# Q and K parts kept per batch in DRAM, and the loads of a batch's stacks merged from 24 to 12

### What does this kernel compute?

```python
h = _layernorm(x, ln1_w, ln1_b)
h = causal_depthwise_conv(h, conv_w)            # 3 taps
q, k, v = jnp.split(h @ attn_w, 3, axis=-1)     # each reshaped to (B, T, 16 heads, 8)
q = q * cos + _rotate_half(q) * sin
k = k * cos + _rotate_half(k) * sin
scores = jnp.einsum('bqhd,bkhd->bhqk', q, k) / jnp.sqrt(8.)
p = jax.nn.softmax(jnp.where(causal, scores, -1e30), axis=-1)
y = jnp.einsum('bhqk,bkhd->bqhd', p, v).reshape(B, T, C)
x = x + y @ proj_w
x = x + moe(layernorm(x))                       # 4 experts, each token goes to one
```

### Which lines change?

The Q and K parts lie in DRAM as (Q or K, batch, part, channel, token) instead of (Q or K, part, channel, all tokens), and the channels are ordered (half, dimension, head) instead of (head, dimension) by permuting the columns of the weights and the rotation table on the host. The eight heads of one dimension are then one run of 4 KB for each partition of a stack. K's three, two and one parts are each loaded by one DMA, and a part of Q that is needed several times is read by one DMA that repeats its source. A batch has 12 loads instead of 24, of the same bytes; each chunk is stored by four DMAs instead of two, in runs of 512 bytes instead of 1 KB.

```diff
--- before.py
+++ after.py
@@ -154,7 +154,7 @@
                  w_router, w_up, w_down, ident_in, rope_in, mask_in, pick_in, before_in, block_in, code_in, out):
     x_tiles = x_in.rearrange("(n p) c -> p n c", p=P)
 
-    qk_dram = nc.dram_tensor("qk_parts", [2, 3, P, TOK], BF16, kind="Internal").ap()
+    qk_dram = nc.dram_tensor("qk_parts", [2, B, 3, P, T], BF16, kind="Internal").ap()
 
 
     sorted_in, sorted_res = ([nc.dram_tensor(f"{name}{g}", [GB * P, w], F32, kind="Internal").ap()
@@ -312,8 +312,8 @@
         s_rem, s_lo = signal("s_rem", 2), signal("s_lo", 2)
         s_tap = signal("s_tap")
         s_v = signal("s_v")
-        s_st = Lanes([sem(f"s_st{u}") for u in range(2)], 32)
-        s_ldst = Lanes([sem(f"s_ldst{u}") for u in range(LANES)], 16 * 24)
+        s_st = Lanes([sem(f"s_st{u}") for u in range(2)], 64)
+        s_ldst = Lanes([sem(f"s_ldst{u}") for u in range(LANES)], 16 * 12)
         s_mrow = Lanes([sem(f"s_mrow{u}") for u in range(LANES)], 64)
         s_S = signal("s_S", NS)
         s_max = signal("s_max", NS)
@@ -380,8 +380,9 @@
 
                 for n in range(2):
                     sp.wait_ge(s_lo.sem, s_lo.done(c, n + 1))
-                    sp.dma_start(qk_dram[n, :, :, ds(c * CH, CH)].rearrange("a p t -> p a t"),
-                                 kq[:, u, n, :, :]).then_inc(s_st.sems[u], 16)
+                    for k in range(SPC):
+                        sp.dma_start(qk_dram[n, c * SPC + k, :, :, :].rearrange("a p t -> p a t"),
+                                     kq[:, u, n, :, k * T:(k + 1) * T]).then_inc(s_st.sems[u], 16)
 
 
             sp.wait_ge(prep_pool, 3)
@@ -393,14 +394,16 @@
 
                 if not isinstance(b, int) or b >= LANES:
                     sp.wait_ge(s_ST.sem, s_ST.done(b - LANES))
-                for n, (dst, split) in enumerate(((QS, Q_PART), (KS, K_PART))):
-                    for k, part in enumerate(split):
-                        for r in range(2):
-                            sp.dma_start(
-                                dst[HALF * r + D * k:HALF * r + D * (k + 1), u, :, :],
-                                qk_dram[n, part, HALF * r:HALF * (r + 1), ds(b * T, T)]
-                                .rearrange("(h d) t -> d h t", d=D),
-                            ).then_inc(s_ldst.sems[u], 16)
+                for r in range(2):
+                    first = HALF * r
+                    for k, count in ((0, 3), (3, 2), (5, 1)):
+                        rows = slice(first + D * k, first + D * (k + count))
+                        parts = qk_dram[1, ds(b, 1), 0:count, HALF * r:HALF * (r + 1), :]
+                        sp.dma_start(KS[rows, u, :, :], parts.rearrange("o a (d h) t -> (o a) d (h t)", h=HP))\
+                          .then_inc(s_ldst.sems[u], 16)
+                        part = qk_dram[0, ds(b, 1), Q_PART[k], HALF * r:HALF * (r + 1), :]
+                        sp.dma_start(QS[rows, u, :, :], part.rearrange("o (d h) t -> o d (h t)", h=HP)
+                                     .to_broadcast([count, D, HP * T])).then_inc(s_ldst.sems[u], 16)
 
             def first_stacks(c, u, turn):
 
@@ -1403,6 +1406,7 @@
 
     turned = np.arange(C).reshape(H, 2, D // 2)[:, ::-1].reshape(-1)
     wq, wk, wv = (g[F + "attn_w"][:, k * C:(k + 1) * C] for k in range(3))
+    by_dim = np.arange(C).reshape(2, HP, D).transpose(0, 2, 1).reshape(-1)
     columns = [g["L0_attn_w_norm"], g["L0_attn_lambda_log"], g[L1 + "time_mix_k"], g[L1 + "time_mix_v"],
                g[L1 + "time_mix_r"], g[L1 + "time_decay"], g[L1 + "time_first"], g[L1 + "ln_w"], g[L1 + "ln_b"],
                g[F + "ln1_w"], g[F + "ln1_b"], g[F + "ln2_w"], g[F + "ln2_b"],
@@ -1412,7 +1416,7 @@
     angle = np.arange(T, dtype=np.float32)[:, None] * freq[None, :]
     angle = np.concatenate([angle, angle], 1).T
     sign = np.where(np.arange(D) < D // 2, -1.0, 1.0)[:, None]
-    rope = np.stack([np.tile(np.cos(angle), (H, 1)), np.tile(np.sin(angle) * sign, (H, 1))], 1).astype(np.float32)
+    rope = np.stack([np.tile(np.cos(angle), (H, 1)), np.tile(np.sin(angle) * sign, (H, 1))], 1).astype(np.float32)[by_dim]
     q, k = np.arange(P)[:, None], np.arange(P)[None, :]
     before = (q < k).astype(np.float32)
     mask = np.stack([np.where(k > q, -1e30, 0.0), np.where(q > k, -1e30, 0.0)], 1).astype(np.float32)
@@ -1422,7 +1426,7 @@
         "w_in": g["L0_attn_W_in"], "w_out": g["L0_attn_W_out"], "w_ffn": g["L0_ffn_weight"].T,
         "disha2": np.concatenate([g["L0_ffn_disha"], g["L0_ffn_disha"]], 0),
         "w_kvr": np.concatenate([g[L1 + "Wk"].T, g[L1 + "Wv"].T, g[L1 + "Wr"].T], 1), "w_o": g[L1 + "Wo"].T,
-        "w_qk": np.concatenate([wq, wq[:, turned], wk, wk[:, turned]], 1), "w_v": wv, "w_proj": g[F + "proj_w"],
+        "w_qk": np.concatenate([w[:, order[by_dim]] for w in (wq, wk) for order in (np.arange(C), turned)], 1), "w_v": wv, "w_proj": g[F + "proj_w"],
         "w_router": g[F + "router_w"], "w_up": g[F + "expert_wv"].transpose(1, 0, 2).reshape(C, E * 2 * FF),
         "w_down": g[F + "expert_proj"].reshape(E, FB, P, C).transpose(2, 0, 1, 3).reshape(P, E * FF),
         "ident": np.eye(P, dtype=np.float32), "rope": rope, "mask": mask,
```

### What does the profiler show before the change?

One profiled execution on the slowest core, in us unless ns is written; L12 is line 12 of the kernel. 1 busy time (PEld: TensorE's weight loads), 2 busy tenths in 40 slices (PEclk: granted clock), 3 DMA queues, 4 the chain that ended last, 5 costly groups with the idle time before them and its releaser, 6 DMA issues.

```text
span 747.5 us, 13050 instructions
## 1 busy us (share of the span) xinstructions
PE 542.2 (73%) x3770; PEld 313.3 (42%) x3787; DVE 427.1 (57%) x1149; ACT 300.8 (40%) x489; POOL 309.3 (41%) x352
## 2 busy tenths in 40 slices
PE   1766255756586459988989888987826599869993
PEld 1433254423343223444434444436724366546662
DVE  6676788899575377666757777723672122212221
ACT  1655025732154240445545554581312144424441
POOL 1343503543177360334334343452057677732222
PEclk9898577988789765699989999996655799979998
DMA  7000600000024440021221222003012222121110
GB/s 199 0 0 1 268 1 0 1 1 0 0 93 123 136 141 16 20 65 53 60 64 49 65 61 62 26 14 158 0 33 63 82 75 83 59 61 52 53 43 6
DMA packets 57000, 42.81 MB, mean 57 GB/s; under 512 B 7919, under 2 KB 54386, under 8 KB 56192
## 3 DMA queue, kind: packets, MB, share of 16 engines
q1 hardware_dynamic: 51104, 34.40, 15.3%
q0 software_dynamic: 3264, 6.32, 2.4%
q10 hardware_dynamic: 2592, 1.61, 0.8%
HBM read 24.44 MB, written 17.99 MB: 57 GB/s over the span
## 4 chain that ended last, share of the span: by engine, by line
PE 30%; issue 19%; SPq 19%; POOL 12%; DVE 11%; ACT 4%; DMA 2%; DVEq 1%; POOLq 0%; ACTq 0%
SPq L399 15%; PE ps L1354 9%; PE ps L1370 4%; PE ps L1208 4%; SPq L426 3%; PE ps L1142 3%; POOL sorted_in L565 2%; POOL sorted_res L565 2%; PE ps L1260 2%; POOL XR L524 2%; ACT stack_k L765 2%; PE ps L1228 2%; DVE mix L927 2%; PE ps L1129 2%; DVE xs L853 2%
## 5 line engine op out<-in xcount | busy, mean ns | idle before, releaser
L995 DVE TENSOR_REDUCE M<-ps 128x2 f32<-128x512 f32 (+1 forms) x192 | 126.3, 685 | 56.5 <-PE ps L1208 54.7
L735 ACT ACTIVATE Pt<-ps 128x1024 f32<-128x1024 f32 x96 | 98.0, 1024 | 113.6 <-PE ps L1216 113.6
L549 POOL TENSOR_SCALAR_AFFINE_SELECT Pt<-Pt 128x512 f32<-128x512 f32 (+1 forms) x96 | 75.5, 787 | 143.9 <-ACT Pt L735 143.9
L1208 PE MATMUL ps<-stack_k,stack_q 48*128 48x256 bf16 (+1 forms) x512 | 83.5, 270 | 17.0 <-DMA stack_q<-hp 14.7
L1098 DVE TENSOR_TENSOR gv<-tr,ps 128x512 f32<-128x512 f32 x38 | 26.2, 688 | 115.8 <-ACT tr L771 115.8
L1354 PE MATMUL ps<-stack_q,stack_k 128*128 x152 | 80.6, 655 | 10.1 <-ACT stack_k L765 10.0
L1216 PE MATMUL ps<-stack_q,stack_k 50*128 50x128 bf16 (+1 forms) x512 | 74.2, 256 | 0.0
L1129 PE MATMUL ps<-ident,xs 128*128 128x128 f32 x128 | 24.6, 325 | 61.9 <-DVE xs L853 57.3
L1260 PE MATMUL ps<-Pt,Vx 128*32 128x128 f32 (+1 forms) x1024 | 64.5, 348 | 4.2 <-ACT xs L726 3.2
L594 POOL DMA_INDIRECT out<-stack_k x38 | 37.5, 987 | 67.3 <-DVE stack_k L1107 61.9
L1177 PE MATMUL ps<-ga,W_qk 128*128 128x512 f32 x64 | 41.9, 815 | 31.2 <-DVE mix L964 27.2
(11 more groups left out here) (152 smaller groups left out, 1053.7 us busy)
## 6 DMA issues: line engine op xcount, KB each, us to landing
qk_parts<-Y SPq DMA_DIRECT2D x16, 384.0 KB, 2.9
stack_q<-qk_parts SPq DMA_DIRECT2D x192, 32.0 KB
stack_k<-qk_parts SPq DMA_DIRECT2D x192, 32.0 KB
sorted_res<-stack_q SPq DMA_DIRECT2D x2, 1225.5 KB, 9.2
stack_k<-sorted_res SPq DMA_DIRECT2D x38, 64.5 KB, 1.9
sorted_in<-stack_q SPq DMA_DIRECT2D x2, 1216.0 KB, 6.8
stack_k<-sorted_in SPq DMA_DIRECT2D x38, 64.0 KB, 2.0
X<-in_x SPq DMA_DIRECT2D x8, 256.0 KB, 6.0
```

The source lines that it names most:

```text
L549: pool.affine_select(part, part, pattern=[[0, 2 * nh], [1, P]], compare_op=ALU.is_ge, fill=zero, base=0, channel_multiplier=-1).then_inc(s ...
L735: nc.scalar.activation(Pt[:, (NG * u + g) % PTS, :].rearrange("p (k n) -> p k n", k=2), ps[:, 2 + 2 * (g % 2):4 + 2 * (g % 2), :], ACT.Exp ...
L995: dve.tensor_reduce(to, src, AX_X, ALU.max).then_inc(s_max.sem, 1)
L1208: return pe.matmul(bank[:, k * w:(k + 1) * w], QS[rows, lane, pair, q], KS[rows, lane, pair, 0:w], start=False, stop=True, skip_group_chec ...
```

### What were the times without the change?

| | before |
|---|---|
| median of 3 runs | 746.97 us (742.35 to 750.32) |
| profiled execution | 749.26 us, span 747.5 us |
| TensorE matmul (PE) busy | 542.2 us (73%) |
| VectorE (DVE) busy | 427.1 us (57%) |
| GpSimd (POOL) busy | 309.3 us (41%) |
| ScalarE (ACT) busy | 300.8 us (40%) |
| main DMA queue | 51104 packets, 34.40 MB, 15.3% of 16 engines |
| line 399 (stack loads) on SyncE's queue, in the chain that ended last | 15% of the span |

### Faster or slower?

The edit cost 1.9% of the run time.

The changed kernel took 765.79 us (752.94 to 773.49, median of 15 runs) where the kernel before took 744.82 us (740.21 to 751.04, 15 runs): slower by 1.9%, ratio 1.0192 with a 95% interval of 1.0145 to 1.0239. Ten of the changed kernel's 15 runs, the profiled one of 769.38 us among them, are slow (over 1.5% above its fastest), and the ratio compares the other five, 752.94 to 763.36 us, with the kernel before. The forecast was 721 us.

A forecast was written before the change was run, and what follows sets the result against it. The prediction took SyncE's issuing queue, not bytes, to bound stage D and the attention loop: 747 less 12 (loop) less 15 (stage D) plus 2 (stores) gives 722 us; it predicted 721 us, between 706 and 740 us.

The forecast's parts named there:

- Two stretches hang on the queue of SyncE, not on bytes: Load issuing holds stage D, where ScalarE waited 18.3 us, and the attention loop, where TensorE waited 13.7 us.
- The price of an issue: On SyncE's queue a merged load keeps the old 0.35 to 0.40 us, about 5 us a batch.
- milder rival: Merged loads issue at 0.64 us: nearly all loop gain stays, little of stage D's, about 732 us; no own chance.
- The loop: Attention loop: steps fall from 13.0 to perhaps 12.2 us, held by TensorE, giving 12 us back over some eleven steps.
- Stage D: First four batches' loads ahead of later chunks' stores: 17 us of issues go, 15 us of ScalarE's wait come back.
- The stores: In stage D, four issues per chunk instead of two, with runs half as long, cost 1 or 2 us.
- The strongest way to the other side: A new load costs 0.9 us to issue or land: no stage D gain, about 752 us; chance of over 1% slower 0.04.
- The clock: A denser TensorE may be granted less clock; no size or chance of its own was given.

### Why was the prediction wrong?

**The main cause.** The change made the kernel slower because its merged loads used few of the DMA engines. The source of a merged load runs over 3 or 2 products outermost. While such loads were issued, 0.22 of 16 DMA engines were busy, 3.5 engines, and moved 79 GB/s, so the 786 thousand bytes of a batch (24 x 32 KB) took 10.0 us against 7.5 us of issuing, and the loads piled up. The small transfers behind them paid: two stores took 2.7 to 2.9 us to issue instead of about 0.4 and one landed 7.3 us after its issue instead of 3.3, so that ScalarE waited 29.1 us for its buffers (29.3 in a second trace) instead of 18.3 and the stretch from the first load to the first mask of the attention was 10 us longer; rows of maxima landed 3.4 to 4.7 us after their issue instead of 1.8. With only the order of the rows turned, so that the source runs over 8 dimensions outermost, with the same twelve loads, the same bytes, the same runs of 4 KB and the same 7.5 us of issuing, the kernel took 725.05 us instead of 765.79, 3% less than the kernel before. With only the loads of three products turned it took 735.98 us, and 11.0 of the 13.5 us of stage D came back. How many engines a load used follows from the packets of the main queue, if a load has one small packet for each of its engines: with all rows turned there are 704 more than in the changed kernel, which is 64 x (8 - 3) for its loads of three and 64 x (8 - 2) for those of two; with the threes turned there are 320 more, 64 x (8 - 3).

The Trainium skill, "DMA: Bandwidth & Descriptors", section "Why a DMA increments its semaphore by 16 and not by 1", states that a DMA runs on the largest number of engines, up to 16, that divides the slowest dimension (not of size 1) of both source and destination, and that from SyncE's queue these are the lowest-numbered ones. By that rule the merged loads run on 3 and 2 engines and the turned ones on 8, and engine 0 has 272 KB of a batch; at the figure of about 27 GiB/s an engine (the same page of the Trainium skill, section "Specifications") that is an estimate of 9.6 us a batch. The traces agree: the packets fit 3, 2 and 8 engines, and a batch took 10.0 us. The 3.5 engines busy on average are more than the 2.8 that an even pace over these shares would give (768 KB over 272 KB, an estimate).

**"Two stretches hang on the queue of SyncE, not on bytes": right of the kernel before, and the step that failed for the one after.** The prediction took it that transfers would stay free because the bytes stayed the same, and its sum had no term for them. In the kernel before, the 94 GB/s of the loads were only the pace of their issues (33 issued, 31 moved in 11 us), so the transfers there did not hold anything. After the merge the same bytes took 10.0 us a batch against 7.5 us of issuing, because the loads ran on fewer engines. Equal bytes are not an equal time to move them: that is the step that failed, and it turned a gain of 3%, which the same loads gave with their rows turned, into a loss of 1.9%.

**The price of an issue: mis-sized.** The prediction kept the old price of 0.35 to 0.40 us a load, about 5 us a batch. Its milder rival, 0.64 us a load with little gain in stage D, 732 us in all, was nearer to the kernel with its rows turned, which took 725.05 us. A merged load took 0.62 to 0.94 us, a batch 7.5 us in stage D and 8.9 us in the loop. This alone didn't make the kernel slower: it was the same in the kernel with the rows turned, which was 3% faster than before.

**The loop: the mechanism right, the condition not met.** The prediction had steps of 12.2 us, held by TensorE, and 12 us back over eleven steps. (Its 13.0 us for a step of the kernel before is one step; the eleven took 13.52 on average. From 13.0 to 12.2 us would be 8.8 us, from 13.52 it is 14.5.) With the rows turned the steps took 12.25 us, TensorE waited 0.3 us for rows of maxima instead of 13.7, and the eleven steps gave back 14.0 us. In the changed kernel they took 13.7 and 14.3 us in two traces, since the rows landed behind the loads.

**Stage D: mis-sized even without the pile-up.** The prediction had 15 us back, out of 17 us of issues that would go; at its own 5 us a batch it would have been 14 us (34 less 20). With the rows turned it was 3.4 us (52.5 to 49.1 us), since two batches of loads still take 15 us of the queue ahead of a chunk's stores. In the changed kernel 10 us were lost.

**The stores: 1 or 2 us expected, none found.** With the stores alone changed the kernel took 744.89 us, ratio 0.9985 (0.9949 to 1.0022).

**The strongest way to the other side: the right kind, given too little weight.** It named a load that costs more than twice as much "to issue or to land" and put 752 us on it, but worked out only the issuing, at 0.9 us a load. The landing was the part that came true; an issue cost 0.62 us on average in stage D and 0.74 in the loop, gaps included. That the kernel got slower than before was given a chance of 0.04.

**The clock: not as feared.** The prediction named a denser TensorE being granted less clock. It went the other way in these traces: in the loop the granted clock was 1.00 with steps of 12.25 us (310 to 453 us), 0.95 before with steps of 13.52, and 0.93 in the changed kernel with steps of 13.70. Over the whole execution TensorE was busy 554.1 us in the changed kernel and 531.9 with the rows turned, for the same 3786 matmul records, at mean clocks of 0.824 and 0.856. So a part of the longer busy time is clock; whether the waits for stores and rows brought the lower clock isn't shown.

### What carries over to other kernels?

Before merging loads, look at what the outermost dimension of the source becomes: a short one (a count of copies or parts) should be put inside and a long one outside, in both access patterns, even if the order of the rows must change. Compare two times for each batch, issuing and moving, and expect the larger; work out the moving time for the new pattern, as the rate seen in the old kernel may be only the pace of its issues (94 GB/s here). A low mean DMA share is no sign that the DMA engines have room: 3.5 of 16 busy was a full queue here.

### What did the runs show of the hardware?

- The packets of a queue tell how many engines its DMAs used: beyond its data, a load had 8, 3 or 2 small packets as its source ran over 8, 3 or 2 entries outermost, and a store from 128 partitions 16 (704, 320 and 256 packets more in three pairs of kernels, each equal to the count). That each small packet stands for one engine is inferred from these counts.
- A merged load (24 or 16 rows of 4 KB) costs more of the issuing queue: 0.62 to 0.94 us in the changed kernel and 0.67 to 0.86 with the rows turned, in the first six loads, against 0.28 us at the median for 8 rows, of 8 runs of 512 bytes or one of 4 KB each. Whether the rows or the shape of the pattern make it dearer wasn't separated.
- A backlog reaches back into the issuing queue: a store took up to 3.2 us to issue behind the merged loads of the changed kernel, 1.05 us at most with the rows turned, and 0.37 us at the least in both kernels.
- Runs of 4 KB instead of 512 bytes, in loads of 8 rows, changed nothing that can be measured: ratio 0.9987 (0.9953 to 1.002).
